# Shorter chains of small VectorE operations in a top-k threshold search: second correction from products made behind the first, flag summed by an accumulator

**Profile.** How to read it: one execution, slowest core, us unless ns; L and a number is a source line. 1 busy time by engine, 2 the same in 40 slices (tenths; PEclk the granted TensorE clock), 3 DMA queues, 4 the chain that set the end, 5 groups by cost and what they waited for, 6 DMA issues and landing times. The chain is left out here.

```text
span 5528.6 us, 87656 instructions
## 1 busy us (share of the span) xinstructions
PE 4069.2 (74%) x22724; PEld 2302.7 (42%) x22724; DVE 3720.2 (67%) x15525; ACT 3162.3 (57%) x5196; POOL 1683.7 (30%) x1119
## 2 busy tenths in 40 slices
PE   6488887777627776776677677767876777677779
PEld 5444444344314443444344434433443444344434
DVE  2222222788678886887788788868886888688821
ACT  1011111688537875886688568856884787478700
POOL 0000000444214433542354244424532444244300
PEclk8788888566656665566566656665676566656689
DMA  2210101000100011001000100010001000100034
GB/s 96 94 76 39 46 39 50 26 17 22 44 11 22 17 33 37 17 22 36 31 22 17 45 26 17 22 45 22 22 21 44 22 17 26 45 18 22 22 138 139
DMA packets 135206, 210.95 MB, mean 38 GB/s; under 512 B 30266, under 2 KB 97350, under 8 KB 130118
## 3 DMA queue, kind: packets, MB, share of 16 engines
q1 hardware_dynamic: 85510, 154.09, 8.3%
q10 hardware_dynamic: 49120, 50.71, 2.6%
HBM read 151.53 MB, written 53.22 MB: 37 GB/s over the span
## 5 line engine op out<-in xcount | busy, mean ns | idle before, releaser
L882 POOL TENSOR_TENSOR near<-side,gap 128x512 f32<-128x512 fp8e4 (+14 forms) x480 | 1071.0, 2248 | 1951.7 <-DVE gap L1276 1207.7
L1052 ACT ACTIVATE junk<-gap,thr 128x512 fp8e4<-128x512 f32 (+14 forms) x960 | 1204.0, 1254 | 297.0 <-DVE thr L1175 255.5
L912 PE MATMUL at_ps_s<-at_kt,at_qt 32*128 32x512 f32 (+3 forms) x2560 | 1002.9, 919 | 296.5 <-DVE gap L1143 254.9
L944 PE MATMUL at_ps_o<-pt,v_sb 128*32 128x128 f32 x8704 | 566.7, 341 | 569.7 <-ACT pt L1036 566.2
L1190 DVE MAX8 cand<-near 128x8 f32<-128x128 f32 (+20 forms) x5280 | 931.7, 252 | 79.6 <-POOL near L882 69.7
L1143 DVE TENSOR_SCALAR_CACHE_REDUCE gap<-at_ps_s 128x1024 f32<-128x1024 f32 (+7 forms) x768 | 670.4, 910 | 349.3 <-PE at_ps_s L919 187.2
L932 PE MATMUL at_ps_t<-at_id_sb,gap 128*128 128x128 f32 x4352 | 868.5, 345 | 0.0
L1036 ACT ACTIVATE pt<-at_ps_t 128x512 f32<-128x512 f32 x1088 | 633.0, 591 | 303.7 <-PE at_ps_t L932 301.7
L1052 ACT ACTIVATE side<-gap,thr 128x512 fp8e4<-128x512 f32 (+14 forms) x480 | 601.4, 1253 | 342.1 <-DVE thr L1180 320.8
L1276 DVE SCALAR_TENSOR_TENSOR gap<-gap,cut,exps 128x512 f32<-128x512 f32 (+14 forms) x480 | 653.3, 1414 | 106.4 <-DVE flag L1239 83.7
L932 PEld LDWEIGHTS at_ps_t<-at_id_sb,gap 128*128 128x128 f32 x4352 | 616.6, 175 | 253.0 <-issue 244.2
(11 more groups left out here) (169 smaller groups left out, 3729.6 us busy)
## 6 DMA issues: line engine op xcount, KB each, us to landing
f_xt<-xt_d SPq DMA_DIRECT2D x128, 512.0 KB
qk_d<-qk SPq DMA_DIRECT2D x16, 1024.0 KB, 3.9
xin<-x SPq DMA_DIRECT2D x16, 512.0 KB, 4.0
xt_d<-xt ACTq DMA_DIRECT2D x16, 512.0 KB, 2.7
h_xt<-xt_d ACTq DMA_DIRECT2D x4, 2048.0 KB, 14.0
w_sb<-wqk SPq DMA_DIRECT2D x8, 1024.0 KB, 6.7
at_kt<-qk_d SPq DMA_DIRECT2D x8, 1024.0 KB, 6.2
at_qt<-qk_d SPq DMA_DIRECT2D x128, 64.0 KB, 2.6
```

Of the source, the lines that this page charges most:

```text
L882: nc.gpsimd.tensor_tensor(near[:, r % 2, 0:n], side[:, r, 0:n], gap_of(s, r, n), ALU.mult).then_inc(near_ready, 1)
L912: mm = pe.matmul(ps_s[:, ch % 2, k:k + w], qt[rows, s % 4], kt[rows, k0 + k:k0 + k + w], start=True, stop=not diagonal, skip_group_check=True)
L944: mm = pe.matmul(ps_o[HD * r:HD * (r + 1), 0:P], v_sb[:, j], pt[:, b % 2, bass.ts(r, P)], start=(j == 0), stop=(j == plan.tile[s]), skip_g ...
L1052: nc.scalar.activation(signs, gap_of(s, r, N), ACT.Sign, bias=thr[:, s % 3, r:r + 1], scale=-ODD, accum_out=sums[:, s % 2, n, r:r + 1], sa ...
```

**Old kernel.**

| what | value |
|---|---|
| median of 3 executions | 5519.84 us (5519.39 to 5526.97) |
| the profiled execution | 5530.44 us |
| its span, first to last instruction | 5528.6 us |
| DVE busy in the span | 3720.2 us (67%) |
| PE busy | 4069.2 us (74%) |
| ACT busy | 3162.3 us (57%) |
| POOL busy | 1683.7 us (30%) |
| DVE busy in the attention, 954 to 5282 us | 3420.8 of 4328 us |

**Task.**

```python
draft = jnp.einsum('bhqd,bhkd->bhqk', qr, kr)          # causal future gets -max
num_remain = max(min(Sq, MIN_REMAIN), Sq - int(Sq * MASK_OUT))   # 205 of 2048
_, draft_indices = jax.lax.top_k(draft, num_remain)
mask = full(neg); mask.at[..., draft_indices].set(0.0); causal
scores = einsum(qr, kr) / sqrt(HD) + mask
out = softmax(scores) @ v, times Wo.T
```

**Modification.** It does five things in the attention's search.

- The constant -0.5 of the miss is multiplied into the slope table where it is made (L659), so that a miss need no longer be scaled: twice the miss is the probe's sum plus a constant, added inside each operation that wants it.
- First correction: the miss (`twice[:, 0]`) is made without a wait, the product with the slope is made from the probe's sum and not from the miss, then the threshold is corrected as before. Behind the threshold's signal two more operations follow without a wait: the square of the miss and a product for the second correction.
- Second correction: made from these products, 11 operations in place of 13; 4 of them without a wait and 6 with one.
- `settle`: the maximum over the candidates moves to the front, and two operations move into the chain's gaps; the operation that writes `bad` also sums it over the heads by its accumulator into a fifth column (an accumulator is read by an instruction of its own, shown as DVE_READ_ACCUMULATOR).
- `check_flag`: PE sums five columns, DVE copies five, and the maximum (L1239) is gone; an increment by DVE's sequencer stands in its place.

```diff
-                V.tensor_tensor(stat[:, 1], sg[:, 2], zr_sb[:, 2], ALU.mult).then_inc(stat_ready, 1)
+                V.scalar_tensor_tensor(stat[:, 1], sg[:, 2], -0.5, zr_sb[:, 2], ALU.mult, ALU.mult).then_inc(stat_ready, 1)
...
-                    pe.matmul(ps_x[0:1, 0:R], ones[:], bad[:], start=True, stop=True).then_inc(flag_ready, 1)
+                    pe.matmul(ps_x[0:1, 0:R + 1], ones[:], bad[:], start=True, stop=True).then_inc(flag_ready, 1)
...
-                    first, off = miss[:, 0], miss[:, n - 1]
-                    step(V.tensor_scalar(off, sums[:, s % 2, n - 1], -0.5, AIM - plan.keys[s] / 2, ALU.mult, ALU.add))
-                    step(V.tensor_tensor(upd[:, 1], off, guess[:, 1, plan.tile[s]], ALU.mult))
-                    if n == 2:
-                        V.tensor_tensor(upd[:, 2], off, off, ALU.mult)
-                        V.tensor_tensor(upd[:, 3], first, first, ALU.mult)
-                        step(V.tensor_tensor(upd[:, 4], first, off, ALU.mult))
-                        step(V.scalar_tensor_tensor(upd[:, 4], upd[:, 4], -0.01, upd[:, 3], ALU.min, ALU.subtract))
-                        step(V.reciprocal(upd[:, 0], upd[:, 4]))
-                        step(V.scalar_tensor_tensor(upd[:, 3], upd[:, 3], -1.0, upd[:, 0], ALU.mult, ALU.mult))
-                        step(V.scalar_tensor_tensor(upd[:, 1], upd[:, 2], NEAR * NEAR, upd[:, 1], ALU.is_gt, ALU.mult))
-                        step(V.tensor_tensor(upd[:, 1], upd[:, 1], upd[:, 3], ALU.mult))
+                    probe_sum, off = sums[:, s % 2, n - 1], plan.keys[s] - 2 * AIM
                     if n == 1:
+                        V.tensor_scalar(twice[:, 0], probe_sum, off, None, ALU.add)
+                        step(V.scalar_tensor_tensor(upd[:, 1], probe_sum, off, guess[:, 1, plan.tile[s]], ALU.add, ALU.mult))
                         V.tensor_tensor(thr[:, s % 3], thr[:, s % 3], upd[:, 1], ALU.add).then_inc(thr_ready[1], 1)
+                        V.tensor_tensor(upd[:, 0], twice[:, 0], twice[:, 0], ALU.mult)
+                        put(V.scalar_tensor_tensor(upd[:, 2], twice[:, 0], -1.0, upd[:, 1], ALU.mult, ALU.mult))
+                        return
+                    if s % NB == 1:
+                        sync()
+                    V.tensor_scalar(twice[:, 1], probe_sum, off, None, ALU.add)
+                    V.scalar_tensor_tensor(upd[:, 4], probe_sum, off, upd[:, 2], ALU.add, ALU.mult)
+                    step(V.scalar_tensor_tensor(upd[:, 3], probe_sum, off, twice[:, 0], ALU.add, ALU.mult))
+                    V.tensor_tensor(twice[:, 1], twice[:, 1], twice[:, 1], ALU.mult)
+                    step(V.scalar_tensor_tensor(upd[:, 1], upd[:, 3], -0.04, upd[:, 0], ALU.min, ALU.subtract))
+                    V.scalar_tensor_tensor(upd[:, 4], twice[:, 1], 4 * NEAR * NEAR, upd[:, 4], ALU.is_gt, ALU.mult)
+                    step(V.reciprocal(upd[:, 3], upd[:, 1]))
+                    step(V.tensor_tensor(upd[:, 1], upd[:, 4], upd[:, 3], ALU.mult))
...
                     dve.wait_ge(probed, PRIMED + 3 * R * m + 3 * R)
+                    V.tensor_reduce(small[:, 1], cand[:, :, :, 7], AX, ALU.max)
                     step(V.tensor_scalar(small[:, 0], sums[:, s % 2, 2], 0.5, plan.keys[s] / 2 - KEEP, ALU.mult, ALU.add))
+                    V.tensor_scalar(small[:, 2], small[:, 0], -(WINDOW - 1) / 2, None, ALU.add)
                     step(V.tensor_tensor(hit[:], rank_sb[:], wide(small[:, 0]), ALU.is_equal))
+                    V.tensor_tensor(small[:, 5], small[:, 2], small[:, 2], ALU.mult)
                     step(V.tensor_tensor(hit[:], hit[:], best[:], ALU.mult))
-                    V.tensor_scalar(small[:, 2], small[:, 0], -(WINDOW - 1) / 2, None, ALU.add)
                     step(V.tensor_reduce(c, hit[:], AX, ALU.add))
-                    V.tensor_tensor(small[:, 5], small[:, 2], small[:, 2], ALU.mult)
-                    step(V.tensor_reduce(small[:, 1], cand[:, :, :, 7], AX, ALU.max))
                     step(V.tensor_tensor(small[:, 3], small[:, 1], c, ALU.is_gt))
-                    last = V.scalar_tensor_tensor(bad[:], small[:, 5], (WINDOW / 2) ** 2, small[:, 3], ALU.is_gt, ALU.max)
+                    last = V.scalar_tensor_tensor(bad[:, 0:R], small[:, 5], (WINDOW / 2) ** 2, small[:, 3], ALU.is_gt, ALU.max,
+                                                  accum_out=bad[:, R:R + 1])
...
-                    V.tensor_copy(flag[:, 0:R], ps_x[0:1, 0:R]).then_inc(flag_read, 1)
+                    V.tensor_copy(flag[:], ps_x[0:1, 0:R + 1]).then_inc(flag_read, 1)
                     dve.wait_ge(flag_read, PRIMED + m + 1)
-                    step(V.tensor_reduce(flag[:, R:R + 1], flag[:, 0:R], AX, ALU.max))
+                    dve.sem_inc(flag_turns)
                     found = dve.value_load(flag[0:1, R:R + 1])
```

More of the change, by code:

```diff
@@ L721, in attention_program @@
         upd = sb("upd", [P, 5, R])
-        miss = sb("miss", [P, 2, R])
+        twice = sb("twice", [P, 2, R])
         cand = sb("cand", [P, R, PARTS, 8])
@@ L728, in attention_program @@
         cut = sb("cut", [P, 2, R])
-        bad = sb("bad", [P, R])
+        bad = sb("bad", [P, R + 1])
         flag = sb("flag", [1, R + 1], I32)
@@ L761, in attention_program @@
         near_turns = sem("near_turns")
+        flag_turns = sem("flag_turns")
         f_weights_in = sem("f_weights_in")
@@ new lines, in better_guess @@
+                    V.tensor_tensor(twice[:, 1], twice[:, 1], twice[:, 1], ALU.mult)
[3 more added lines that the diff above has]
+                    step(V.tensor_tensor(upd[:, 1], upd[:, 4], upd[:, 3], ALU.mult))
+                    step(V.tensor_tensor(upd[:, 3], thr[:, s % 3], upd[:, 1], ALU.add))
@@ L1183, in candidates @@
+                    step(V.tensor_scalar(upd[:, 1], upd[:, 3], LEAST, None, ALU.max))
+                    V.tensor_scalar(thr[:, s % 3].bitcast(I32), upd[:, 1].bitcast(I32), -2, None,
+                                    ALU.bitwise_and).then_inc(thr_ready[2], 1)
                 def candidates(s, r, between):
@@ L1230, in settle @@
                         step(V.tensor_scalar(c, c, floor_sb[:, 0:1], None, ALU.max))
-                        last = V.tensor_scalar(bad[:], bad[:], floor_sb[:, 1:2], None, ALU.mult)
+                        last = V.scalar_tensor_tensor(bad[:, 0:R], bad[:, 0:R], floor_sb[:, 1:2], bad[:, 0:R], ALU.mult, ALU.mult,
+                                                      accum_out=bad[:, R:R + 1])
                     last.then_inc(bad_ready, 1)
```

**Estimate beforehand.** The prediction took one loop through DVE's thread as the bound, no engine being full. Terms 74.4 + 16.8 + 6.7 - 3.0 + 1.8 - 4 = 92.7 us took the 5519.8 us median to 5427, range 5395 to 5475 (8 in 10).

**Outcome.** Change in run time: -1.8%.

The changed kernel takes 5425.95 us (median of 4, 5413.05 to 5429.21), the kernel before beside it 5522.59 us: a ratio of 0.9818, 95% interval 0.9804 to 0.9831, so 93 to 108 us less. The forecast was 5427. Its profiled execution took 5423.82 us with a span of 5422.0. The total came out as forecast; not all its terms did, and the misses cancelled. That is what the rest is about.

The account below looks back on a forecast made before the run.

Parts of the forecast that it names:

- The loop: DVE corrects, ACT probes, DVE corrects again, checks the flag and keeps; other engines wait for DVE's thread, so its second correction counts fully.
- Rival (a): PE takes DVE's place as the bound: 5473 us if half the saving returns as waits, 5520 if all; chance 0.12.
- The second correction: DVE's chain L1160 to L1180: 2.31 to 1.69 us, saving 0.62 us in all 120 searches, 74.4 us.
- Rival (b): Waits between DVE's operations were free and only the operation count matters: 36 us gained, 5484 us; chance 0.06.
- The flag: DVE's flag check: the reduce at L1239 goes, a sequencer increment replaces it; 0.14 us saved per search, 16.8 us.
- the jump: Branch behind the flag, moved with the code: idle time ahead of keep 13 us less to 21 more, taken as no change.
- The cover of the flag: PE's flag sum ended 0.80 us ahead of DVE's copy; 0.18 us should remain, so the flag isn't last to come.
- Settle: Maximum L1224 moved ahead of the chain, accumulator read added: net 0.03 us in 59 searches, 1.8 us saved.
- The first correction: DVE's operations to L1175: 0.55 to 0.44 us, 6.7 us saved in 61 searches; two later operations cost 3.0 us in 59.
- POOL's hold: POOL's tiles hold DVE's operations in 40 searches: between 20 us lost and 6 gained, taken as 4 us lost.
- The terms 6.7, -3.0 and -4: Around the first correction: 6.7 us from an earlier threshold, 3.0 lost to two added operations, 4 lost to POOL's tiles.
- Slower (c): The second correction's new product order worsens thresholds, so more bisections at 73 us each; two more give 5573 us; chance 0.04.

**Why the prediction held, and where it didn't.**

**The loop** is right. 0.84 us ahead of the second correction cost all of 101 us, behind the first half of it, and DVE's waits for PE's scores stayed at 280 to 290 us. Rival (a) falls.

**The second correction**: 1.69 us forecast, 1.67 measured; 74.4 us against 77.5. The price of 0.08 us for an operation without a wait holds for scalar_tensor_tensor too. Rival (b) falls: five waits put back cost 87 us. With them the 11 operations still take 0.14 us less than the 13 did, 17 us in all, the prediction's other price; that is what the count is worth, far from rival (b)'s 48 us. With (b) falls, for operations of 128x4, the rule of the Trainium skill in "VectorE: DVE Perf Modes", section "The DRAIN you can't avoid", that chaining without semaphores saves nothing: the measurement decides, 0.08 us against 0.20 from start to start.

**The flag** is the step that failed. I took 16.8 us; the profile shows 2.8. The term was mis-sized by giving the reduce's 0.14 us in full: the increment by the sequencer takes part of it back, and where the jump is short, copy to keep is 0.92 to 0.94 in place of 1.00 to 1.01 us, 0.08 less and not 0.14. That makes 10 us; the other 7 went to longer jumps, as in the steps with 1280, 896 and 256 keys, 1.25 to 1.29 us in place of 1.02 or 1.03. I had priced the jump from 13 us less to 21 more and taken zero. Where the wait is put on the load itself, 12 us come back. The cover of the flag was right: in the tightest steps PE's sum now ends 0.15 us ahead of the copy (0.18 forecast).

**Settle** failed to the other side: 1.8 us taken, 18.2 us shorter in DVE's time. The accumulator's read is hidden, 0.00 in place of 0.08 us, and the unwaited operations in the gaps of the chain were worth 0.12 us a search, 0.25 to 0.36 in the steps where POOL holds its first operation. What is hidden ahead of ACT's probe is taken off again: alone, some 11 of 17.1 us. In the changed kernel, in the steps where DVE doesn't wait for ACT in all groups, settle is 12 us shorter and the waits 5 longer: some 7 us are left.

**The first correction**: 0.41 us in place of 0.55 where nothing holds it (0.44 forecast). POOL's hold was mis-sized. I took a caught product as an addition, up to 20 us lost; but the threshold that had been caught is free now, and the hold only passed on. In the four steps where POOL holds and DVE doesn't wait for ACT, the way from the first correction's start to settle is 0.03 us longer, 0.9 us in all. In the step that corrects the search with 1152 keys the threshold is 0.86 us earlier, 7 us over the eight groups, the gain that I had as a bound of 6. The terms 6.7, -3.0 and -4 add up to nearly nothing; in the profile the first correction and what follows it gave some 15 us, 11 of them by earlier thresholds in the five steps where DVE waits for ACT in all groups. The section "SBUF: two separate sides" of "SBUF — State Buffer" in the Trainium skill, a lock held for a whole instruction, agrees with the product that is caught: it starts 0.14 us behind the start of POOL's gap tile and ends with it, in all 40 searches. But L1166, whose two inputs are one tile read twice, starts 0.07 us behind that start and takes 0.155 us: it is never held, so the price isn't one POOL instruction for each.

**What no term had** comes to nearly nothing. In the five steps where DVE waits for ACT's second probe in all groups (1792 to 1408 keys), the way from the first threshold to the second correction is 15.8 us shorter in sum, 11.3 of it with 1664 keys, where PE's granted clock is higher. Against it stand the keeps (7.5 us longer), the way from the end of a step to the next first correction (5.2), the last step of a group (2.0) and the way between groups (1.4). So what the flag didn't give came from the first correction and from settle, which I had both taken too low. The total of 93 us met 100 by the ratio by a right main term and by errors that cancel, and that is luck.

**Slower (c)**: one bisection of 31 rounds as before, answering to the earlier trace rows:

```profile
L1263 DVE TENSOR_TENSOR f_try<-f_bits,bits_sb x31: 159/160/160, 1550.4 to 1620.8; 128x1 int32<-128x1 int32 x31
```

**What to carry to other kernels.**

In a chain of tiny operations, price each by its distance to the next start in the trace, waited and unwaited, and find first whether the chain is on the loop: the same 0.84 us cost 102 us in one place and 51 in another. Put independent operations into the gaps behind waited ones, and put what nobody waits for yet away from stretches in which another engine's tiles hold such operations up, as POOL's did here. Add up an expected sum by terms and read each term afterwards; a total that agrees can hide a term that is off by 14 us.

**What the runs showed that was not expected.**

An operation's accumulator read can be free behind a 128x4 operation: the next operation started 0.10 us after L1228 with it, as without. A wait on a semaphore carried by an increment of the sequencer costs more ahead of a register load than a wait on the load itself: 0.05 us more of the way from copy to keep in most steps. The way from the flag's copy past the branch to keep takes about 0.9 or about 1.25 us by step, and kernels whose code lies elsewhere had other steps long; in most of the long ones it is 0.56 us from the end of the branch to keep, in the short ones 0.24. And PE's granted clock in a step with the same instructions was 0.67 in one group and 0.78 in another of the same execution, 39.2 and 37.2 us, so a small gain on DVE can come with a gain or a loss of 2 us a step whose cause the runs don't show.
